# A 5x5 depthwise convolution on TensorE: two plain float32 matmuls per channel over 8x16 blocks instead of nine split ones

**Profiler page.** One profiled execution on the slowest core, in us unless ns is written; L12 is line 12 of the kernel. 1 busy time (PEld: TensorE's weight loads), 2 busy tenths in 40 slices (PEclk: granted clock), 3 DMA queues, 4 the chain that ended last, 5 costly groups with the idle time before them and its releaser, 6 DMA issues. The chain is left out here.

```text
span 1525.5 us, 34807 instructions
## 1 busy us (share of the span) xinstructions
PE 1443.7 (95%) x11127; PEld 1340.2 (88%) x11127; DVE 1325.6 (87%) x2477; ACT 973.1 (64%) x1671; POOL 490.2 (32%) x375
## 2 busy tenths in 40 slices
PE   5999999999996999999999999999999899999998
PEld 4998988898885988899998889999888799999997
DVE  5999999999996999999999999999999566676675
ACT  3666666665664766667686666767766366666664
POOL 4343333333331111011011110101110377777775
PEclk9999999999998999999999999999999899999999
DMA  5556657557567877776666777666662455555552
GB/s 137 155 162 202 196 161 216 176 181 214 157 196 209 198 180 192 199 173 171 163 162 174 191 191 202 165 166 170 160 179 77 145 159 160 157 165 160 157 158 76
DMA packets 265756, 259.75 MB, mean 170 GB/s; under 512 B 13440, under 2 KB 226688, under 8 KB 259584
## 3 DMA queue, kind: packets, MB, share of 16 engines
q1 hardware_dynamic: 265728, 259.40, 61.9%
HBM read 158.69 MB, written 100.66 MB: 170 GB/s over the span
## 5 line engine op out<-in xcount | busy, mean ns | idle before, releaser
L714 PE MATMUL ps_dw<-raw_hi,hankel_hi 128*128 128x256 f32 x1152 | 348.2, 302 | 23.1 <-DVE raw_lo L879 9.6
L716 PE MATMUL ps_dw<-raw_hi,hankel_lo 128*128 128x256 f32 x1152 | 332.0, 288 | 0.0
L715 PE MATMUL ps_dw<-raw_lo,hankel_hi 128*128 128x256 f32 x1152 | 331.7, 288 | 0.0
L714 PEld LDWEIGHTS ps_dw<-raw_hi,hankel_hi 128*128 128x128 f32 x1152 | 220.8, 192 | 32.7 <-issue 32.7
L879 DVE TENSOR_TENSOR raw_lo<-raw_stage,raw_hi 128x256 fp32r<-128x256 f32 x384 | 233.5, 651 | 12.6 <-ACT raw_hi L817 7.9
L817 ACT CAST raw_hi<-raw_stage 128x512 fp32r<-128x512 f32 x192 | 228.4, 1190 | 9.9 <-DMA raw_stage<-raw_qkv 9.9
L715 PEld LDWEIGHTS ps_dw<-raw_lo,hankel_hi 128*128 128x128 f32 x1152 | 220.9, 192 | 0.0
L716 PEld LDWEIGHTS ps_dw<-raw_hi,hankel_lo 128*128 128x128 f32 x1152 | 220.3, 191 | 0.0
L875 DVE TENSOR_TENSOR hankel_lo<-hankel,hankel_hi 128x768 fp32r<-128x768 f32 x192 | 185.3, 965 | 8.5 <-ACT hankel_hi L812 8.5
L1161 POOL TENSOR_TENSOR att_t_lo<-att_t,att_t_hi 128x1024 fp32r<-128x1024 f32 x64 | 151.6, 2368 | 88.1 <-ACT att_t_hi L1134 88.1
L812 ACT CAST hankel_hi<-hankel 128x768 fp32r<-128x768 f32 x192 | 161.5, 842 | 4.2 <-DVE dw_v L949 3.6
(11 more groups left out here) (146 smaller groups left out, 3608.4 us busy)
## 6 DMA issues: line engine op xcount, KB each, us to landing
raw_stage<-raw_qkv SPq DMA_DIRECT2D x48, 1024.0 KB, 8.8
raw_qkv<-raw_stage SPq DMA_DIRECT2D x15, 3072.0 KB, 12.4
hankel<-in_taps SPq DMA_DIRECT2D x96, 292.0 KB, 5.9
hankel<-in_taps SPq DMA_DIRECT2D x96, 290.0 KB, 6.6
x_in<-in_x SPq DMA_DIRECT2D x64, 256.0 KB, 3.5
x_steps<-x SPq DMA_DIRECT2D x64, 256.0 KB, 2.3
q_aggregated<-raw_stage SPq DMA_DIRECT2D x256, 64.0 KB, 2.0
raw_stage<-q_aggregated SPq DMA_DIRECT2D x64, 256.0 KB, 3.4
```

The costliest lines, as they stand in the source:

```text
L714: pe.matmul(out, hankel_hi[k][:, c, at], raw_hi[k][:, c, :, tiles], start=m == 0, stop=False)
L715: pe.matmul(out, hankel_hi[k][:, c, at], raw_lo[k][:, c, :, tiles], start=False, stop=False)
L716: mm = pe.matmul(out, hankel_lo[k][:, c, at], raw_hi[k][:, c, :, tiles], start=False, stop=m == 2)
```

**Timings so far.**

| | before |
|---|---|
| time, median of 3 runs | 1526.58 us (1523.6 to 1528.08) |
| span of the profiled execution | 1525.5 us |
| TensorE matmul busy | 1443.7 us (95%) |
| TensorE weight load busy | 1340.2 us (88%) |
| VectorE busy | 1325.6 us (87%) |
| ScalarE busy | 973.1 us (64%) |
| GpSimd busy | 490.2 us (32%) |
| DMA | 259.75 MB, mean 170 GB/s |
| matmuls of the convolution (L714 to L716) | 3 x 1152, first 483.1 us, last after 1181.5 us |

**Reference program.**

```python
qkv = jnp.einsum('oc,bchw->bohw', w_qkv, x)
dw = jax.lax.conv_general_dilated(qkv, w_dw, window_strides=(1, 1), padding=[(2, 2), (2, 2)],
                                  dimension_numbers=('NCHW', 'OIHW', 'NCHW'), feature_group_count=qkv.shape[1])
agg = jnp.einsum('goi,bgihw->bgohw', w_pw, dw.reshape(B, G, I, H, W)).reshape(B, G * O, H, W)
ms = jnp.concatenate([qkv, agg], axis=1)
# _relu_linear_att(ms): per head of 8 dimensions, relu on q and k, v with a row of ones
kv = jnp.einsum('bhnd,bhne->bhde', k, v)
out = jnp.einsum('bhnd,bhde->bhne', q, kv)
out = out[..., :-1] / (out[..., -1:] + ATT_EPS)
```

**Patch.** A tile of 128 tokens becomes an image block of 8 rows and 16 columns. The outputs of a block need its own 128 inputs and a halo of two rows and columns around it, 112 more, which are placed on 112 of the 128 partitions of a second tile: left and right sides (24 partitions each) and the rows above and below (32 each). Each channel then takes two plain float32 matmuls: the band of 128x128 over the block and the one over the halo, for all 256 blocks. Both operands are read with a step of 8 elements, since the 8 channels of a group lie side by side in SBUF. The splits on ScalarE and VectorE go. The halo is read again from `raw_qkv`: four loads for each group by SyncE, four small ones for the corners by GpSimd, and ScalarE then zeroes what lies outside the image, with four activations for each group. The bands come from DRAM in five loads for each group, in rows of 4 KB. Stage A writes the split x1 in the order of blocks, and stage C turns the order back in two activations of ScalarE. K^T v uses four column tiles of 32 columns, 64 matmuls for each head of 34 columns instead of 16 of 130.

```diff
+BR, BC = 8, 16
+BLOCKS = W // BC
+TAP = 5
+EDGE = TAP // 2
+BAND_ROWS = BR + 2 * EDGE + BR - 1
+BAND_COLS = BC + 2 * EDGE
+BAND_ROW = BC * D
+BAND = BAND_ROWS * BAND_ROW
+WINDOW = BR * BAND_ROW
+GROUP_BANDS = BAND_COLS * BAND
+TAPS_LOADS = 5
+HALO_LOADS, CORNER_LOADS = 4, 4
+LEFT, RIGHT, TOP, BOTTOM = 0, QUADRANT, 2 * QUADRANT, 3 * QUADRANT
+SIDE_ROWS = EDGE * (BR + 2 * EDGE)
...
-    for first in range(0, P, QUADRANT):
-        left, right = max(0, TAPS_FIRST - (first + QUADRANT - 1)), min(3 * P, TAPS_END - first)
-        sp.dma_start(keep["hankel"][s][first:first + QUADRANT, :, left:right],
-                     bass.AP(args["taps"].tensor, (s * HEADS + h) * D * TAPS_ROW + first + left,
-                             [[1, QUADRANT], [TAPS_ROW, D], [1, right - left]])).then_inc(keep["taps_loaded"][s], 16)
+    core, halo = keep["hankel"][s][:, 0, :], keep["hankel"][s][:, 1, :]
+    for dst, row, col, rows in ((core, EDGE, EDGE, [[BAND, BC], [BAND_ROW, BR]]),
+                                (halo[LEFT:LEFT + SIDE_ROWS], 0, 0, [[BAND_ROW, BR + 2 * EDGE], [BAND, EDGE]]),
+                                (halo[RIGHT:RIGHT + SIDE_ROWS], 0, EDGE + BC, [[BAND_ROW, BR + 2 * EDGE], [BAND, EDGE]]),
+                                (halo[TOP:TOP + QUADRANT], 0, EDGE, [[BAND, BC], [BAND_ROW, EDGE]]),
+                                (halo[BOTTOM:BOTTOM + QUADRANT], EDGE + BR, EDGE, [[BAND, BC], [BAND_ROW, EDGE]])):
+        sp.dma_start(dst, bass.AP(args["bands"].tensor, (s * HEADS + h) * GROUP_BANDS + col * BAND + row * BAND_ROW,
+                                  [*rows, [1, WINDOW]])).then_inc(keep["taps_loaded"][s], 16)
+def raw_rows(raw_dram, h, s, col, row, shift, rows):
+    return bass.AP(raw_dram[:].tensor, (s * HEADS + h) * P * TILES * D + (col * BR + row) * TILES * D + shift * D, rows)
+TILE_ROW = TILES * D
+COL_STEP, ROW_STEP = BR * TILE_ROW, TILE_ROW
+ABOVE, BELOW = -BLOCKS, BLOCKS
+def load_raw(sp, keep, raw_dram, h, s):
+    halo = keep["halo"][s]
+    sp.dma_start(keep["stage"][:, s * TILE_ROW:(s + 1) * TILE_ROW],
+                 raw_dram[bass.ds(s * HEADS + h, 1), :, :].rearrange("g p t -> (g p) t")).then_inc(keep["raw_loaded"][s], 16)
+    strip = [[COL_STEP, BC], [ROW_STEP, EDGE], [1, TILE_ROW]]
+    sp.dma_start(halo[TOP:TOP + QUADRANT, :], raw_rows(raw_dram, h, s, 0, BR - EDGE, ABOVE, strip)).then_inc(keep["halo_loaded"][s], 16)
+    sp.dma_start(halo[BOTTOM:BOTTOM + QUADRANT, :], raw_rows(raw_dram, h, s, 0, 0, BELOW, strip)).then_inc(keep["halo_loaded"][s], 16)
+    side = [[ROW_STEP, BR], [COL_STEP, EDGE], [1, TILE_ROW]]
+    for first, col, shift in ((LEFT, BC - EDGE, -1), (RIGHT, 0, 1)):
+        sp.dma_start(halo[first + EDGE * EDGE:first + EDGE * (EDGE + BR), :],
+                     raw_rows(raw_dram, h, s, col, 0, shift, side)).then_inc(keep["halo_loaded"][s], 16)
+def load_corners(pool, keep, raw_dram, h, s):
+    halo = keep["halo"][s]
+    rows = [[ROW_STEP, EDGE], [COL_STEP, EDGE], [1, TILE_ROW]]
+    for first, col, shift in ((LEFT, BC - EDGE, -1), (RIGHT, 0, 1)):
+        pool.dma_start(halo[first:first + EDGE * EDGE, :],
+                       raw_rows(raw_dram, h, s, col, BR - EDGE, ABOVE + shift, rows)).then_inc(keep["corners_loaded"][s], 16)
+        pool.dma_start(halo[first + SIDE_ROWS - EDGE * EDGE:first + SIDE_ROWS, :],
+                       raw_rows(raw_dram, h, s, col, 0, BELOW + shift, rows)).then_inc(keep["corners_loaded"][s], 16)
...
-                    act.copy(x1_hi[:, jb % 2, :], x1[:, jb, :]).then_inc(x1_hi_done, 1)
+                    act.copy(by_block(x1_hi[:, jb % 2, :]), x1[:, jb, :].rearrange("p (r c) -> p r c", r=BR)).then_inc(x1_hi_done, 1)
...
-                    pool.tensor_tensor(x1_lo[:, jb % 2, :], x1[:, jb, :], x1_hi[:, jb % 2, :].bitcast(F32), ALU.subtract).then_inc(x1_lo_done, 1)
+                    pool.tensor_tensor(by_block(x1_lo[:, jb % 2, :]), x1[:, jb, :].rearrange("p (r c) -> p r c", r=BR),
+                                       by_block(x1_hi[:, jb % 2, :]).bitcast(F32), ALU.subtract).then_inc(x1_lo_done, 1)
...
-                        sp.wait_ge(taps_lo_done, PAIRS * n)
+                        sp.wait_ge(dw_mm, PAIRS * n)
                     load_taps(sp, args, keep, hl, sl)
-                    if past(n, 1):
-                        sp.wait_ge(raw_lo_done, PAIRS * n)
-                    else:
+                    if not past(n, 1):
                         sp.wait_ge(keep["head_stored"][sl], 16)
                     if not past(h, 1) and s == 1:
                         sp.wait_ge(raw_stored, ALL_STORED)
-                    load_raw(hl, sl)
+                    load_raw(sp, keep, raw_dram, hl, sl)
...
             def convolve(h, s, k):
                 pair = HEAD_PAIRS * h + PAIRS * s + k
-                pe.wait_ge(taps_lo_done, pair + 1)
-                pe.wait_ge(raw_lo_done, pair + 1)
+                if k == 0:
+                    pe.wait_ge(taps_loaded[s], 16 * TAPS_LOADS * (h + 1))
+                    pe.wait_ge(raw_loaded[s], 16 * (h + 1))
+                    pe.wait_ge(edges_zeroed, KINDS * h + s + 1)
                 if past(pair, 2):
                     pe.wait_ge(dw_out, pair - 1)
                 for c in range(2):
-                    out = ps_dw[k % 2][:, c, :].rearrange("p (b t) -> p b t", b=B)
-                    for m in range(3):
-                        at = slice(m * P, (m + 1) * P)
-                        tiles = slice(m, m + BATCH_TILES)
-                        pe.matmul(out, hankel_hi[k][:, c, at], raw_hi[k][:, c, :, tiles], start=m == 0, stop=False)
-                        pe.matmul(out, hankel_hi[k][:, c, at], raw_lo[k][:, c, :, tiles], start=False, stop=False)
-                        mm = pe.matmul(out, hankel_lo[k][:, c, at], raw_hi[k][:, c, :, tiles], start=False, stop=m == 2)
+                    d = 2 * k + c
+                    pe.matmul(ps_dw[k % 2][:, c, :], weights[s][0][:, :, d], raw[s][:, :, d], start=True, stop=False)
+                    mm = pe.matmul(ps_dw[k % 2][:, c, :], weights[s][1][:, :, d], halo[s][:, :, d], start=False, stop=True)
                 mm.then_inc(dw_mm, 1)
...
-            def kv_part(h, i):
-                if i == 0:
-                    pe.wait_ge(pw_out, HEAD_CHUNKS * (h + 1))
-                    pe.wait_ge(dw_out, HEAD_PAIRS * (h + 1))
-                if i == 0 and past(h, 1):
-                    pe.wait_ge(kv_out, 3 * h)
-                if i == 1 and past(h, 1):
+            def kv_part(h):
+                pe.wait_ge(pw_out, HEAD_CHUNKS * (h + 1))
+                pe.wait_ge(dw_out, HEAD_PAIRS * (h + 1))
+                if past(h, 1):
+                    pe.wait_ge(kv_out, h)
+                for b in range(B):
+                    for half in range(2):
+                        for g in range(QUADS):
+                            rows = slice(g * QUADRANT, (g + 1) * QUADRANT)
+                            mm = pe.matmul(ps_kv[0][rows, b * KVQ:(b + 1) * KVQ], k_agg[:, 2 * b + half, rows],
+                                           dw_v[:, 2 * b + half, g, :], start=half == 0, stop=half == 1)
+                mm.then_inc(kv_mm, 1)
...
-            def taps_upper(h, s, k):
-                pair = HEAD_PAIRS * h + PAIRS * s + k
-                if k == 0:
-                    act.wait_ge(corners_done, KINDS * h + s + 1)
-                if past(pair, PAIRS):
-                    act.wait_ge(dw_mm, pair - PAIRS + 1)
-                act.copy(hankel_hi[k][:], hankel[s][:, 2 * k:2 * k + 2, :]).then_inc(taps_hi_done, 1)
-            def raw_upper(h, s, k):
-                if k == 0:
-                    act.wait_ge(raw_loaded[s], 16 * (h + 1))
-                act.copy(raw_hi[k][:, :, :, 1:1 + BATCH_TILES],
-                         raw[s][:, :, 2 * k:2 * k + 2].rearrange("p (b t) c -> p c b t", b=B)).then_inc(raw_hi_done, 1)
+            def zero_edges(h, s, side):
+                n = KINDS * h + s
+                if side == 0:
+                    act.wait_ge(halo_loaded[s], 16 * HALO_LOADS * (h + 1))
+                    act.wait_ge(corners_loaded[s], 16 * CORNER_LOADS * (h + 1))
+                    images = halo[s].rearrange("p (b r c) d -> p b r (c d)", b=B, c=BLOCKS)
+                    for i, row in enumerate((0, BR - 1)):
+                        edge = images[:, :, row, :]
+                        zero = act.activation(edge, edge, ACT.Copy, scale=keep["consts"][:, EDGES + i:EDGES + i + 1])
+                    zero.then_inc(rows_zeroed, 1)
+                else:
+                    act.wait_ge(rows_zeroed, n + 1)
+                    columns = halo[s].rearrange("p (t c) d -> p t c d", c=BLOCKS)
+                    for i, col in enumerate((0, BLOCKS - 1)):
+                        edge = columns[:, :, col, :]
+                        zero = act.activation(edge, edge, ACT.Copy, scale=keep["consts"][:, EDGES + 2 + i:EDGES + 3 + i])
+                    zero.then_inc(edges_zeroed, 1)
...
-            def split_lo(h, s, k):
```

(161 more changed lines are left out.)

26 lines of the change are left out of this document (6 added, 20 removed).

**Effect.** The edit cost 14.6% of the run time.

| | before | after |
|---|---|---|
| time, median of 4 runs each | 1527.33 us (1523.6 to 1528.1) | 1748.93 us (1748.79 to 1749.54) |
| ratio to before | | 1.1456 (95% interval 1.144 to 1.1473) |
| span of the profiled execution | 1525.5 us | 1747.8 us |
| start of the convolution | 483.1 us | 489.1 us |
| last matmul of the convolution starts | about 1182 us | 1407.9 us |

What follows compares the result with a forecast made beforehand. The prediction took TensorE and VectorE together to bound the 700 us middle stage, leaving TensorE after the change. From 1526.6 us it took 112 for the middle stage, added 5 for the later start and 42 for stage A: 1461 us, range 1395 to 1610.

Steps and rivals of the forecast that it cites:

- The price of the new matmuls: Stage B convolution: 48 plain float32 matmuls at 0.43 us, 20.6 us a head in place of about 27, gaining 6.4 us.
- strongest way to be slower: Stage B: the 32-byte step doubles TensorE's float32 passes, convolution 41 us a head, kernel about 1790 us; slower had chance 0.36.
- Waits on VectorE that go: Stage B: some TensorE waits on VectorE vanish, raising the gain from 6.4 to 7 us a head, 112 us in all.
- K^T v neutral: Stage B: K^T v on four column tiles neither gains nor loses time.
- the forecast's 5 us: Start of stage B: the first group of the convolution starts some 5 us later.
- 42 us lost in stage A: Stage A: strided x1 writes slow ScalarE and GpSimd by 1.4 us together, each of 64 steps 0.65 us longer, 42 us.
- The DMA just keeps up: Stage B: DMA rises from about 7.7 to 10 MB a head, in rows of 4 to 8 KB, and just keeps up.

**Why the prediction was wrong.**

The main cause of the measured outcome: the moving data of the two new matmuls lie 32 bytes apart in SBUF, and a plain float32 matmul of 256 columns then takes 0.93 us on the array instead of 0.43. With packed moving data and nothing else changed a matmul took 0.475 us (with packed weights as well, 0.43) and the kernel 1625 us; with packed weights alone it took 0.92 us and the kernel 1733 us. With steps of 8 and of 16 bytes in the moving data, all else alike, it took 0.48 and 0.92 us. So a channel costs 1.86 us, where the nine split matmuls that it replaces had cost 1.12 us.

- **The price of the new matmuls: the step that failed.** The forecast took 0.43 us for 256 columns, a little more than twice the 0.20 us of a plain float32 matmul of 128 columns whose operands are packed, and from it a gain of 6.4 us a head. Measured were 24 x 1.86 = 44.6 us a head against 27, a loss of 17.6 us a head, 282 us in all. The 0.43 us is right for packed operands, so it was the layout that was left out of the sum, not the arithmetic. The evidence lay in the trace of before: ScalarE took 1.16 us with reads 32 bytes apart against 0.62 packed, and VectorE 0.65 us for 256 such elements (L879 in the rows of before below) where it took 0.97 us for 768 packed ones (L875), 2.5 ns against 1.3 ns an element. The forecast named this as its strongest way to be slower and priced it at about 1790 us; it gave slower 0.36, and 1749 us came. It should have been the likeliest case: two engines showed the doubling at the very tile that TensorE was to read, and no row of the forecast showed a stepped matmul that went free.

```profile
L879 DVE TENSOR_TENSOR raw_lo<-raw_stage,raw_hi 128x256 fp32r<-128x256 f32 x384 | 233.5, 651 | 12.6 <-ACT raw_hi L817 7.9
L875 DVE TENSOR_TENSOR hankel_lo<-hankel,hankel_hi 128x768 fp32r<-128x768 f32 x192 | 185.3, 965 | 8.5 <-ACT hankel_hi L812 8.5
```

- **Waits on VectorE that go: right in kind, too small in size.** TensorE idled 38 us in stage B before (700 less 662) and 7 us after (920.5 less 913.3). That is 30 us; the forecast put 0.6 us a head on it, 10 us.
- **K^T v neutral: wrong, it gains.** Before, three parts of 12, 12 and 8 records took 1.26 us, 1.26 us and 0.81 us, 3.3 us a head (the distances between starts in the lines below). On four column tiles all 128 records take 1.23 to 1.45 us, 1.38 us on the mean of 15 heads. That is 1.9 us a head, 31 us in all. The columns that stream through are nearly the same, 32 x 130 = 4160 before and 128 x 34 = 4352 after, and at the pace of before, 0.8 ns a column, 4352 of them one after another would take about 3.5 us (an estimate from 3.3 us for 4160). They took 1.38, from which the author infers that the column tiles work side by side in part.

```profile
707.38 1.51 PE L772 MATMUL ps_kvb<-dw_v,raw_stage 128*128 128x130 f32 x12
708.64 0.37 PE L714 MATMUL ps_dw<-raw_hi,hankel_hi 128*128 128x256 f32 x1
...
714.54 1.06 PE L772 MATMUL ps_kvb<-dw_v,raw_stage 128*128 128x130 f32 x8
715.35 0.37 PE L714 MATMUL ps_dw<-raw_hi,hankel_hi 128*128 128x256 f32 x1
```

- **The sum by these terms:** +282 - 30 - 31 = +221 us, and 220 were measured for stage B. The stage starts 6 us later: TensorE waits 15.1 us ahead of it, until halo and corners have landed and are zeroed, where before it waited 9.6 us; here the forecast's 5 us was right. Behind the stage the kernel is about 4 us shorter, for a reason that was not looked into. Together this is the 222 us between the spans.
- **42 us lost in stage A: wrong, 0.5 us was lost.** The last k^T v of the stage starts at 472.9 us, before at 472.4. ScalarE's cast with writes 32 bytes apart did double, from 0.62 to 1.21 us on the mean. GpSimd's subtraction, for which the same growth was assumed, went from 1.41 to 1.57 us. Together that is 0.75 us, just the slack that the forecast had read, where it had put in 1.4 us. It did not go quite free: the transposes ahead of the matmul that needs the subtraction start 0.59 us ahead of it on the mean, before 0.41, which is some 12 us over the stage. TensorE made that up elsewhere, 5 us of it in front of those transposes, which need a multiplication of VectorE that had become faster (last part). So that the stage kept its length was in part luck. A step that doubles one engine's time need not double another's: GpSimd went from 2.8 to 3.1 ns an element.
- **The DMA just keeps up: true only because TensorE was slow.** In the changed kernel the matmul on the halo never waits, the convolution waits only some 4 us behind its first group, and the DMA is not the cause of the 14.6%. But with both operands packed the kernel took 1634 us, still 7% above before, with the DMA engines busy 0.90 of an 801 us stage and ScalarE waiting 433 us for the halo. A quarter of the bands instead of all brought it to 1559 us. So the step hid a second limit, the arrival of the data: 155.8 MB in place of 122.5 MB in stage B, where the packed kernel moved 194 GB/s. How far it is bytes and how far the order of the loads was not separated. The forecast's own terms asked for more than that: 10 MB in the 36.7 us that it left for a head is about 270 GB/s, while stage B before moved 175 GB/s with the engines busy 0.70, which is 250 GB/s if it is scaled to fully busy (an estimate). It gave rows of 4 to 8 KB as the reason and no rate for them. Even without the 32-byte step, the change as it stands would not have paid; what the stage would take with a DMA that followed was not measured.

**What to carry to other kernels.**

Before a matmul is priced from another one's row, compare the steps of the operands in SBUF, not only type and size: a float32 moving operand whose elements lie 16 or 32 bytes apart took twice the time here (0.92 and 0.93 us against 0.475), and a step of 8 bytes cost nothing (0.48 us). If ScalarE or VectorE already takes twice as long on a tile as on a packed one, as here with 1.16 against 0.62 us and 2.5 against 1.3 ns an element, make the same of TensorE the first case of the forecast, not the exception. And where a change trades arithmetic for bytes, set the GB/s that the forecast needs against the mean that the stage has reached: the next limit may lie right behind the one that is removed.

**What the runs showed of the hardware.**

- Stepped weights cost much less than stepped data. A load of 128 columns took 0.313 us with a 32-byte step and 0.19 to 0.21 us packed; under matmuls of 0.93 us that was worth 16 us in the whole kernel, and under matmuls with packed data it was 0.475 instead of 0.43 us each.
- A multiplication of VectorE in stage A, with two inputs in SBUF, took 0.91 us on the mean before and 0.43 us after, though the change does not touch it. Before, its two instructions overlapped GpSimd's subtraction; after, the longer cast moved GpSimd's start behind them. The timelines of before and after:

```profile
300.37 1.85 DVE L534 TENSOR_TENSOR probs<-exps,row_inv 64x256 f32<-64x256 f32 x2
```

```profile
299.74 0.85 DVE L591 TENSOR_TENSOR probs<-exps,row_inv 64x256 f32<-64x256 f32 x2
```

  GpSimd's subtraction runs from 300.53 to 301.94 in the first and starts at 300.53 in the second, when the two instructions of VectorE are all but over. The overlap with GpSimd goes together with the longer time in these two traces; no run here took the overlap away by itself, so that it is the cause was not shown. Over stage A the distance from TensorE's matmuls for v to the transposes that wait for this multiplication fell from 58.4 to 53.6 us.
- With its faster matmuls TensorE waited for data, and in part of the stage it ran at half the clock. With both operands packed, the same instruction took 0.43 us at a granted clock of 1.00 and 0.85 us at 0.50, within 31 us of one trace. The clock fell while TensorE stood idle for 6.9 us: 1.00 from 834 to 836 us, 0.50 from 838 to 840. At 848 to 850 us, with TensorE busy since 840.9, it was 1.00 again. No run tested what sets it.
